# Router, routing tables and the final sum of a top-2 expert layer moved into the attention stage and into accumulating scatters

### What is the reference?

```python
x = x + _L1_xattn_ref(_layernorm(x), ctx_1024, ctx_1024)     # 16 heads of 16, window 128
x = x + _L1_ffn_ref(_layernorm(x), router_weight, w1, w2)

def _L1_ffn_ref(hidden_states, router_weight, w1, w2):
    x = hidden_states.reshape(-1, h)
    probs = jax.nn.softmax(x @ router_weight, axis=-1)
    _, topk_idx = jax.lax.top_k(probs, 2)
    routing_map = jax.nn.one_hot(topk_idx, 8, dtype=probs.dtype).sum(axis=1)
    local_probs = probs * routing_map
    y = jnp.einsum('th,ehf->tef', x, w1)
    y1, y2 = jnp.split(y, 2, axis=-1)
    o = jnp.einsum('tef,efh->teh', jax.nn.silu(y1) * y2, w2)
    return jnp.einsum('teh,te->th', o, local_probs).reshape(s, b, h)
```

### What was edited?

The stages of router, routing, inversion and combination go. In step n of the attention, VectorE now takes the moments of batch n-1, GpSimd computes scale and shift, ScalarE normalises, TensorE transposes, and one step later TensorE multiplies by the router weights. For each pair of batches VectorE compares every logit with every other, marks the two best experts, and forms the probabilities; TensorE and GpSimd count ranks; GpSimd scatters the token numbers by indirect DMA into a table in DRAM, with room for every expert at a fixed base. The normalisation of the queries stays on VectorE and moves from the third to the fourth group of a step. SyncE stores x after the attention straight into the output, and the normalised tokens with their eight probabilities into rows of 264 numbers. After the last batch the same chain runs for it alone, and `dve_jobs`, some 25 tiny operations on one partition, makes the list of jobs (71 in place of 72). In the experts stage SyncE fetches each job's 128 token numbers from the table, VectorE picks the gate of the job's expert out of the gathered row and multiplies it into the hidden values, and the result rows are scattered with an add into the output, each scatter waiting until the one before it has landed.

```diff
-JOBS = 72
-SLOTS = JOBS * P
+JOBS = 71
+ROWS = EXPERTS * NT + EXPERTS
+WIDE = D + EXPERTS
...
-                step(i * 2 + 1, i, 1)
-                step(i * 2 + 2, i + 1, 0)
+            for n in range(7):
+                step(n, n // 2, n % 2)
+            with eng.Fori(0, (B - LEAD - 7) // 2) as i:
+                step(i * 2 + 7, i + 3, 1)
+                step(i * 2 + 8, i + 4, 0)
...
+        def sp_store_x3(sp, n):
+            sp.wait_ge(x3_ready, n + 1)
...
+            sp.dma_start(out[bass.ds(n * S, S)].rearrange("(t p) d -> p t d", p=P), k.xr[:, bass.ds(n * TT, TT)]).then_inc(out_stored, 16)
+        def sp_store_x3n(sp, n, p):
+            sp.wait_ge(x3_normed, n + 1)
...
+            rows = x3n[bass.ds(j * (2 * S) + t0 * P, (t1 - t0) * P), D:WIDE]
+            sp.dma_start(rows.rearrange("(t p) e -> p t e", p=P), prob[:, t0:t1]).then_inc(p_stored, 16)
...
+            def pool_scale(pool, n, p):
+                pool.wait_ge(x3_moments, n + 1)
...
+                nc.gpsimd.tensor_scalar(spread3[:], moments[:, :, 1], EPS, None, ALU.add)
+                pool.drain()
+                nc.gpsimd.tensor_tensor(rstd3[:, p], spread3[:], k.neghalf[:, 0:TT], ALU.pow)
+                pool.drain()
+                nc.gpsimd.tensor_tensor(spread3[:], moments[:, :, 0], rstd3[:, p], ALU.mult)
+                pool.drain()
+                nc.gpsimd.tensor_scalar(shift3[:, p], spread3[:], -1.0, None, ALU.mult).then_inc(x3_scaled, 1)
...
+            def pool_scatter(pool, t, ready):
+                pool.wait_ge(slots_ready, ready)
...
+                for c in range(2):
+                    pool.indirect_dma_start(table, bass.IndirectOffsetOnAxis(ap=slot[:, c, t:t + 1], axis=0),
+                                            token[:, t:t + 1], None).then_inc(scattered, 16)
...
+                        if g == 3 and earlier(n, 1):
+                            pool_scale(pool, n - 1, 1 - p)
+                        if g == 1 and p == 0 and earlier(n, 4):
+                            pool_count(pool, i - 1, i - 2, 0, 2 * TT)
+                        if p == 1 and earlier(n, 5):
+                            if g == 1:
+                                pool_slots(pool, i - 2, i - 1, (i - 2) * (4 * TT * 16), 0, 2 * TT)
+                            if g in (4, 7):
+                                pool_scatter(pool, g // 5, i - 1)
+                        if p == 0 and earlier(n, 6) and g in (4, 7):
+                            pool_scatter(pool, TT + g // 5, i - 2)
...
+            def act_x3(act, n, i, p):
+                act.wait_ge(x3_scaled, n + 1)
...
+                for t in range(TT):
+                    m = nc.scalar.activation(xn3[:, p, t], k.xr[:, bass.ds(n * TT + t, 1)].rearrange("p t d -> p (t d)"), ACT.Identity,
+                                             bias=shift3[:, p, t:t + 1], scale=rstd3[:, p, t:t + 1])
+                m.then_inc(x3_normed, 1)
...
+                        if g == 5 and earlier(n, 1):
+                            act_x3(act, n - 1, i - 1 + p, 1 - p)
+                        if g == 6 and p == 1 and earlier(n, 3):
+                            act_exp(act, i, 0, 2 * TT)
+                        if g == G - 1 and earlier(n, 1):
+                            act_x3_turned(act, n - 1, q_view if has(n + 1) else late_turn)
...
+            def dve_compare(dve, t0, t1):
...
+                nc.vector.tensor_reduce(peak[:, t0:t1], logits[:, t0:t1], X, ALU.max)
+                other, own = (logits[:, t0:t1].unsqueeze(a).to_broadcast(shape) for a in (2, 3))
+                nc.vector.tensor_tensor(above[:, t0:t1], other, own, ALU.is_gt)
+                nc.vector.tensor_tensor(equal[:, t0:t1], other, own, ALU.is_equal)
+                dve.drain()
+                nc.vector.tensor_tensor(below[:, t0:t1], logits[:, t0:t1], peak[:, t0:t1].unsqueeze(2).to_broadcast([P, t1 - t0, EXPERTS]),
...
+            def dve_choose(dve, t0, t1):
...
+                nc.vector.tensor_tensor(equal[:, t0:t1], equal[:, t0:t1], k.earlier[:].unsqueeze(1).to_broadcast(shape), ALU.mult)
+                dve.drain()
+                nc.vector.tensor_tensor(above[:, t0:t1], above[:, t0:t1], equal[:, t0:t1], ALU.add)
+                dve.drain()
+                nc.vector.tensor_reduce(better[:, t0:t1], above[:, t0:t1], X, ALU.add)
+                dve.drain()
+                nc.vector.tensor_scalar(chosen[:, t0:t1], better[:, t0:t1], 1.5, None, ALU.is_lt).then_inc(chosen_ready, 1)
...
+            def dve_pick(dve, ready, bank, t0, t1):
+                dve.wait_ge(ranked, ready)
...
+                nc.vector.tensor_tensor(picked[:, t0:t1], chosen[:, t0:t1], rank, ALU.mult)
+                dve.drain()
+                nc.vector.tensor_reduce(places[:, 1, t0:t1], picked[:, t0:t1], X, ALU.max)
+                nc.vector.tensor_reduce(both_slots[:, t0:t1], picked[:, t0:t1], X, ALU.add).then_inc(picked_ready, 1)
...
-                            dve_norm(dve, n + LEAD)
...
-                        if g == 4 and (not isinstance(n, int) or n > 0):
+                        if g == 2 and earlier(n, 1):
                             dve_moments(dve, n - 1)
+                        if g == 3 and has(n + LEAD):
+                            dve_norm(dve, n + LEAD)
+                        if g == 0 and earlier(n, 2):
+                            dve_logits(dve, n - 2, p, ps_m[:, 0])
+                        if p == 1 and earlier(n, 3):
+                            if g == 4:
+                                dve_compare(dve, 0, 2 * TT)
+                            if g == 6:
+                                dve_choose(dve, 0, 2 * TT)
+                            if g == 7:
+                                dve_prob(dve, i, i - 1, 0, 2 * TT)
...
+                    if p == 0 and earlier(n, 4):
+                        dve_pick(dve, i - 1, ps_m[:, 1], 0, 2 * TT)
...
+                dve_pick(dve, last + 2, ps_s[:, 1], TT, 2 * TT)
+                dve_jobs(dve)
...
+            def pe_x3(pe, n, p, view):
+                pe.wait_ge(x3_normed, n + 1)
+                for c in range(CH):
+                    for t in range(TT):
+                        m = nc.tensor.transpose(view[:, c, t * P:(t + 1) * P], xn3[:, p, t, c * P:(c + 1) * P], k.ident[:])
...
+            def pe_logits(pe, n, bank):
+                pe.wait_ge(x3T_out, n + 1)
+                for t in range(TT):
+                    for c in range(CH):
+                        m = nc.tensor.matmul(by_expert(bank)[:, t], x3T[:, c, t * P:(t + 1) * P], wr[:, c], start=(c == 0), stop=(c == CH - 1),
+                                             skip_group_check=True)
...
+            def pe_rank(pe, ready, bank, t0, t1):
+                pe.wait_ge(counted, ready)
...
+                nc.tensor.matmul(rank, k.upper[:], chosen[:, t0:t1].rearrange("p t e -> p (t e)"), start=True, stop=False,
+                                 skip_group_check=True)
+                nc.tensor.matmul(rank, k.ones[:], k.count[:, t0:t1].rearrange("p t e -> p (t e)"), start=False, stop=True,
+                                 skip_group_check=True).then_inc(ranked, 1)
...
+                                pe_logits(pe, n - 2, ps_m[:, 0])
...
+                        if g == 6 and earlier(n, 1):
+                            after(pe, o_read, n)
+                            pe.wait_ge(q_rest, min(n + LEAD + 1, B) if isinstance(n, int) else n + LEAD + 1)
+                            if not front:
+                                pe.wait_ge(max_done, HEADS * B)
+                            pe_x3(pe, n - 1, 1 - p, q_view if front else late_turn)
+                        if g == 7 and p == 0 and earlier(n, 4):
+                            pe.wait_ge(tm_out, 2 * n + 3)
...
+                        first = sp.value_load(k.job_row[0:1, bass.ds(n, 1)], min_val=0, max_val=(ROWS - 1) * P)
+                        sp.wait_ge(listed[p], i * 16 + 16)
...
+                        sp.dma_start(k.tokens[:, bass.ds(n, 1)], table[bass.ds(first, P)]).then_inc(listed[p], 16)
...
+                    after(pool, added, n * 16)
...
-                    pool.indirect_dma_start(ys, bass.IndirectOffsetOnAxis(ap=row[:, p:p + 1], axis=0), yt[:, p], None).then_inc(stored[p], 16)
+                    pool.indirect_dma_start(out, bass.IndirectOffsetOnAxis(ap=row[:, p:p + 1], axis=0), yt[:, p], None,
+                                            compute_op=ALU.add).then_inc(added, 16)
...
+                def gate_of(n, p):
+                    e = dve.value_load(k.job_expert[0:1, bass.ds(n, 1)], min_val=0, max_val=EXPERTS - 1)
+                    dve.wait_ge(tx_done, n + 1)
+                    dve.sem_inc(gate_seen, 1)
+                    nc.vector.tensor_copy(gate[:, p:p + 1], xb[:, p, bass.ds(e + D, 1)]).then_inc(gate_ready, 1)
...
+                    dve.drain()
+                    if not isinstance(n, int) or n < JOBS - 1:
+                        gate_of(n + 1, 1 - p)
...
```

(118 more changed lines are left out.)

509 lines of the change are left out of this document (178 added, 331 removed).

### What did one profiled run look like?

One profiled execution on the slowest core, in us unless ns is written; L12 is line 12 of the kernel. 1 busy time (PEld: TensorE's weight loads), 2 busy tenths in 40 slices (PEclk: granted clock), 3 DMA queues, 4 the chain that ended last, 5 costly groups with the idle time before them and its releaser, 6 DMA issues. The chain is left out here.

```text
span 1429.4 us, 24216 instructions
## 1 busy us (share of the span) xinstructions
PE 1144.2 (80%) x6166; PEld 802.4 (56%) x6167; DVE 853.0 (60%) x2033; ACT 409.0 (29%) x755; POOL 620.7 (43%) x798
## 2 busy tenths in 40 slices
PE   4888416899999998278889888888379999999960
PEld 3766204566666665145555555548376777777740
DVE  2656572888888887367777777744582222222217
ACT  1434102212222221024444444442103333333310
POOL 0555431665656665235445554540003444444420
PEclk8999667999999999669999999995559999999985
DMA  5566403101110100135565555512001111111129
GB/s 163 173 216 200 133 3 87 45 23 44 44 43 23 44 0 1 61 94 139 122 146 135 111 135 136 136 41 93 25 8 48 62 62 62 62 62 62 60 60 333
DMA packets 92149, 124.96 MB, mean 87 GB/s; under 512 B 12353, under 2 KB 73666, under 8 KB 92114
## 3 DMA queue, kind: packets, MB, share of 16 engines
q1 hardware_dynamic: 68434, 78.78, 20.8%
q0 software_dynamic: 14080, 32.92, 7.0%
q10 hardware_dynamic: 9600, 12.85, 3.0%
HBM read 86.32 MB, written 37.78 MB: 87 GB/s over the span
## 5 line engine op out<-in xcount | busy, mean ns | idle before, releaser
L1195 DVE TENSOR_REDUCE c_negmax<-c_ps_s 128x2 f32<-128x512 f32 x256 | 164.5, 683 | 53.5 <-PE c_ps_s L1291 53.2
L1801 PE MATMUL e_ps_h<-w,e_xT 128*128 x576 | 185.0, 465 | 1.5 <-ACT e_xT L1721 1.5
L1163 ACT ACTIVATE c_probs<-c_ps_t 128x1024 f32<-128x1024 f32 x128 | 131.0, 1023 | 127.7 <-PE c_ps_t L1303 127.7
L896 PE MATMUL f_ps_h<-guT,b_qT 128*128 128x352 f32 x512 | 163.8, 475 | 3.8 <-ACT b_qT L743 3.7
L1695 POOL DMA_INDIRECT e_x<-x3n,e_idx x72 | 69.8, 969 | 169.9 <-DVE e_idx L1761 165.0
L1316 PE MATMUL c_ps_o<-c_probs,c_va 128*32 128x256 f32 x1024 | 121.1, 385 | 17.9 <-POOL c_probs L1090 17.9
L1801 PEld LDWEIGHTS e_ps_h<-w,e_xT 128*128 128x128 f32 x576 | 104.8, 192 | 49.1 <-issue 4.0
L896 PEld LDWEIGHTS f_ps_h<-guT,b_qT 128*128 128x128 f32 x512 | 97.7, 196 | 58.5 <-issue 10.3
L1761 DVE COPY e_idx<-token 128x1 int32 (+1 forms) x72 | 11.0, 154 | 171.7 <-PE e_ps_x L1790 171.3
L907 PE MATMUL f_ps_d<-dnT,f_hqT 128*128 128x256 f32 (+1 forms) x384 | 97.1, 395 | 19.1 <-DVE x L814 17.2
L1818 PE MATMUL e_ps_y<-w,e_gT 128*128 (+1 forms) x432 | 105.5, 380 | 1.4 <-ACT e_gT L1728 1.4
(11 more groups left out here) (282 smaller groups left out, 2157.4 us busy)
## 6 DMA issues: line engine op xcount, KB each, us to landing
o_y<-expert_out SPq DMA_DIRECT2D x32, 256.0 KB, 4.8
k_parts<-a_kp POOLq DMA_DIRECT2D x16, 384.0 KB, 3.0
c_kst<-k_parts SPq DMA_DIRECT2D x32, 192.0 KB
q_parts<-c_qp SPq DMA_DIRECT2D x16, 384.0 KB, 9.5
c_qst<-q_parts SPq DMA_DIRECT2D x32, 192.0 KB
w<-in_L_ffn_w_dram ACTq DMA_DIRECT2D x8, 704.0 KB, 5.9
a_x<-in_x_dram SPq DMA_DIRECT2D x16, 256.0 KB, 3.9
a_ctx<-in_ctx_dram SPq DMA_DIRECT2D x16, 256.0 KB, 4.7
```

Source lines behind the costliest of these rows:

```text
L896: a = nc.tensor.matmul(ps_h[:, q, 0:HALF], qT[:, p, t, c], k.guT[:, c, q * HALF:(q + 1) * HALF], start=(c == 0), stop=(c == CH - 1))
L1163: nc.scalar.activation(probs[:, g % 4], ps_t[:].rearrange("p h (t s) -> p h t s", t=TT), ACT.Exp).then_inc(exp_done, 1)
L1195: nc.vector.tensor_reduce(negmax[:, h], ps_s[:, j].rearrange("p (t s) -> p t s", t=TT), X, ALU.max, negate=True).then_inc(max_done, 1)
L1801: m = nc.tensor.matmul(ps_h[:, p, q, 0:EF], xT[:, p, c], w1[:, bass.ds(off + (c * 2 * EF + q * EF), EF)], start=(c == 0), stop=(c == CH - 1))
```

### How long did it take before?

| what | value |
| --- | --- |
| median of three runs | 1433.52 us (1425.73 to 1436.11) |
| the profiled execution | 1431.03 us, span 1429.4 us |
| TensorE busy / VectorE busy / GpSimd busy, share of the span | 80% / 60% / 43% |
| window attention | up to 968 us |
| router, routing and inversion | 968 to 1074 us |
| experts, 72 jobs | 1074 to 1386 us |
| combination of the two results with x | 1386 to 1429.4 us |

### What happened to the run time?

The edit cost 9.9% of the run time.

The changed kernel took 1571.77 us (median of four runs, 1564.66 to 1579.55), against 1430.88 us for the kernel before on the same occasions (1425.73 to 1436.11). The ratio is 1.0986, with a 95% interval of 1.0916 to 1.1055: slower by about 10%. The profiled execution took 1573.08 us.

What follows compares the result with a forecast made beforehand. The kernel was taken as bound stage by stage: the last stage moving bytes, router, routing and inversion mostly chains of small steps, TensorE filling the jobs. 1433.5 - 149 - 4 + 31 + 37 + 6 = 1354 us, range 1318 to 1412.

Steps and rivals of the forecast that it cites:

- What the change removes: Router, routing and inversion (106 us) and the last stage (43.4 us): nothing else overlaps them, so about 149 us go.
- one job fewer: Experts: one job fewer saves the distance between two scatters, 4.2 us.
- The tail behind the last batch: After the attention: some 45 dependent small steps with two landings, 28 us, plus 3 us to fetch the first token lists.
- The attention: Attention steps: added TensorE and VectorE work, with VectorE level with TensorE every second step, costs 2.3 us a step, 37 us.
- the adding scatter still fits: Experts: 0.99 us of issue and 2.4 us to landing fit a 4.2 us job, even waiting for the scatter before.
- its rival: Experts: adding scatter lands 3 us later, serial chain of 6.4 us a job sets the limit, about 1504 us; slower: 0.07.
- the gate copy: Experts: the gate copy ahead of the product on VectorE may add 0.1 us a job, 6 us.

### Why was the prediction wrong?

The main cause of the slowdown is the 64 indirect DMAs that write token numbers, 128 times 4 bytes each, into neighbouring slots of a table in DRAM, the experts' lists of tokens. With them left out the kernel took 1364.5 us, where the changed kernel took 1571.8 us and the kernel before 1425.1 us: without their cost the change would have been a gain of about 60 us. With the same scatters writing slots 64 bytes apart it took 1443.2 us, so about 128 of the 207 us come from the slots lying side by side. The scatters still cost some 79 us then, and the change would still not have paid. These are single executions, and the four of the changed kernel lie within 15 us of each other.

- **What the change removes was right.** The prediction took 149 us for the router, routing, inversion and combination, and 4 us for one job fewer. The combination's part shows, by 32 of its 43 us: the time behind the last product of the experts fell from 47.2 to 15.3 us. The rest was given back.
- **The tail behind the last batch was the first step that failed.** The prediction put 31 us there, with scatters as small steps and two landings of 2.4 us, the landing of the plain scatter of 1 KB rows. Measured are 122 us to the first job, more than the 110 us before. Without the table scatters the stretch takes 35.4 us, so the arithmetic was sized about right; what was mis-sized is the landing. Four scatters kept a drain (an instruction that holds GpSimd until its earlier ones are done) waiting until 17.7 to 19.8 us after the first issue, eight until 31.2 us, which is 4 to 5 us each, while the DMA engines show 0.03 busy; 22 of the 64 scatters are issued from the end of the last step on.
- **The attention was the second.** The prediction added 37 us, from the work on TensorE and VectorE alone. Measured are +133 us. Without the table scatters it is +23 us, so the work was even over-estimated. The scatters were counted as instructions of GpSimd, off the critical path, and not as DMAs that others must wait behind: GpSimd also issues the small DMAs that carry the rows of the scores' maxima to TensorE, and TensorE's waits for these rows rose from 6.4 to 66.0 us (700 to 1060 us). With the rows on ScalarE's queue the waits were still 47.3 us, and SyncE's store of the query parts landed after 17.6 us where it had taken 10.1: DMAs on ScalarE's and SyncE's queues are late too, not only those on the queue of the scatters. A second term, which the prediction had at nothing, is TensorE's clock. After these idle times the granted clock falls: its mean is 0.99 in the attention before and 0.81 from 760 to 1101 us, and a product of transposed scores takes 322 ns in place of 274. Of the 106 us that the scatters cost in steps 5 to 14, 65 are idle time of TensorE and 41 are the same products at the lower clock.
- **That the adding scatter still fits was the third.** The prediction took 0.99 us of issue and 2.4 us to landing from the plain scatter and let TensorE, at 4.2 us a job, set the pace; it named the other case as its rival, with 5.4 us to landing and about 156 us. The rival is real but small: the chain does limit the experts, at 1.58 us of issue, 3.8 us to landing and 4.64 us a job, and with the rows written and not added a job takes 4.18 us again. It costs 27 us of the experts (333.3 against 306.4), not 156. The 6 us that the prediction had for the gate copy do not show.
- **Without the scatters the kernel comes within 10 us of the forecast, in part by luck.** Against 1354 us it took 1364.5, but the attention came out 14 us below its term, and the experts, with the adding scatter, some 18 us above theirs.
- **It is at drains that the tail waits.** On GpSimd a drain also waited for its indirect DMAs. With slots apart the 46.3 us of gaps ahead of GpSimd's counts (three of them) fell to 3.9 us with the drains still there; with semaphores in place of the drains, and the slots side by side, the stretch fell only to 98.7 us, from 122 us in the changed kernel and from 111.5 and 112.7 us in two other runs that left it as it is, because the next waits, for the slots and for the end of the stage, are ended by the same landing.

The Trainium skill, page "DMA: Bandwidth & Descriptors", section "Issuing engines are not separate DMA queues", says that DMAs of all issuing engines run on the same 16 DMA engines and interleave. The run with the rows on ScalarE's queue fits that: the rows left GpSimd's queue and were late all the same, 47.3 us of waits.

The Trainium skill, page "DMA: Bandwidth & Descriptors", section "Specifications", says that transfers below 512 B make the DMA engine read, modify and write. No run here tests that limit, because all writes of the table lie below it. Below it, size is not what counted here: 4 bytes and 64 bytes, both at 64 bytes' distance, land after the same 3.4 us.

Open stays how neighbouring writes get in each other's way; no run shows the mechanism inside the DMA engines or the memory, nor why DMAs on other queues are late while the scatters land, and no distance but 4 and 64 bytes was tried. Open is also the split of the 79 us between scatters 64 bytes apart and none.

### What carries over to other kernels?

An indirect DMA has two prices, the instruction and the landing, and the second is paid by whoever is next in the DMA engines or at a drain. Before moving a scatter beside latency-critical transfers, take its landing from a scatter of the same shape: scatters of 128 neighbouring 4-byte slots cost 4 to 5 us each in a row, where one of 1 KB rows landed after 2.4 us, and giving each slot 64 bytes won 128 us. A scatter that adds and must wait for the one before is a serial chain; compare issue wait plus landing (here 4.64 us) with the time of a job before counting on it to fit.

### What did the runs show of the hardware that was not expected?

- Scatters of 128 numbers into neighbouring 4-byte slots took 4 to 5 us each when four or eight were issued in a row, with a DMA share of 0.03; 64 bytes apart they landed after a median of 3.4 us, and 64-byte rows after 3.4 us as well.
- While such scatters land, DMAs on other queues are late: SyncE's store of the query parts took 17.6 us to land against 10.1 us before, and TensorE still waited 47.3 us for the rows when ScalarE's queue carried them.
- A drain of GpSimd waited up to 18.9 us for its indirect DMAs.
- An indirect DMA that adds is issued in 1.58 us and lands after 3.8 us; one that writes the same rows takes 0.98 us of issue, and the plain scatter of such rows in the kernel before landed after 2.4 us.
